# An output projection that takes over the rows, banks and splits of the expert stage before it

### Which function is being tuned?

```python
def reference(x, Wq, Wk, Wv, Wo, head_scales, gate_w, W, atoms, eaw, importance, mask_idx):
    # x: 8 x 512 x 512, 4096 tokens of 512 columns
    xn = layernorm(x)
    # attention: 8 heads, 2 key/value heads, DH = 64, rotary embedding, causal
    q, k, v = rope(xn @ Wq), rope(xn @ Wk), xn @ Wv
    out = softmax(mask(q @ k.T * DH ** -0.5)) @ v
    geo = softmax(mask(qp[..., :, None] * kp[..., None, :])) @ v   # qp, kp: 3 columns of q, k on fixed directions
    out = out + head_scales * (geo - out)
    s = out @ Wo
    # eight experts, the best two of each token; expert e's matrix is W.T plus a sparse delta
    top_w, top_idx = top_k(clip(xn @ gate_w.T, -50, 50), 2)
    rw = softmax(top_w)
    weighted = (softmax(eaw) @ atoms) * sigmoid(importance)
    rows, cols = mask_idx // H, mask_idx % H
    vals = einsum('tk,tks->ts', rw, weighted[top_idx])
    f = xn @ W.T + segment_sum((xn[:, cols] * vals).T, rows).T
    return x + s * silu(f)
```

### Which lines change?

The output stage uses the expert stage's buffers, banks and helpers: heads are loaded into XG, transposed into TB by the same rows_in, split by ScalarE (leading part) and VectorE (low part) into XGTH and XGTL, four tiles ahead, and multiplied into the four YB banks. The first four tiles of heads are loaded during the last eight expert tiles and transposed during the last four. Wo's leading part is made by ScalarE and its low part by VectorE in the middle of the expert stage (tile 36), into space outside the experts' matrices. Ten residual tiles are loaded at the head of the expert stage, and from then on each is loaded ten tiles ahead. All loops of both stages are unrolled, so that the small copies of an index or gate column (GI, FI, GG) fall away and the gather or the scaling reads the column itself. The row lists are taken at the top of the last attention step, and ScalarE's casts of the experts' matrices come ahead of its first splits of rows.

```diff
-        WT = keep("WT", [P, NC, C])
+        spreads = ExitStack()
+        WT = spreads.enter_context(nc.sbuf_tensor("WT", [P, NC, C], F32))
+        spreads.close()
+        WOH = keep("WOH", [P, NC, C], F32R)
...
-        AOL = rb("AOL", [P, NI, C])
+        last_heads = ExitStack()
+        AOL = last_heads.enter_context(nc.sbuf_tensor("AOL", [P, NI, C], F32))
+        last_heads.close()
+        WOL = rb("WOL", [P, NC, C], F32R)
...
         WOR = AOL
-        WOH = keep("WOH", [P, NC, C], F32R)
-        WOL = keep("WOL", [P, NC, C], F32R)
-        FI = [[keep(f"FI{k}{m}", [P, 1], I32) for m in range(TOPK)] for k in range(FS)]
         FY = [[keep(f"FY{k}{m}", [P, C]) for m in range(TOPK)] for k in range(FS)]
-        FX = [keep(f"FX{k}", [P, C]) for k in range(FS)]
-        FA = [keep(f"FA{k}", [P, C]) for k in range(FS)]
-        FATH = [keep(f"FATH{k}", [P, NC, P], F32R) for k in range(2)]
-        FATL = [keep(f"FATL{k}", [P, NC, P], F32R) for k in range(2)]
         FO = [keep(f"FO{k}", [P, C]) for k in range(FS)]
+        keep("rest_of_experts", [P, NC * E * C - 3 * FS * C])
+        FX += [keep(f"FX{k}", [P, C]) for k in range(len(FX), XS_AHEAD)]
...
-            with sp.Fori(0, NJ // 4) as q:
-                made = [sp.snap(q * 4 + (k + 5)) for k in range(4)]
-                row = [sp.snap(q * (4 * P) + k * P) for k in range(4)]
-                for k in range(4):
-                    sp.wait_ge(yg_made, made[k])
-                    sp.dma_start(y_d[bass.ds(row[k], P), :], YG[k % 2]).then_inc(y_out[k % 2], 16)
-
-            sp.wait_ge(yg_made, NJ + 4)
-            for k in range(FS):
-                sp.dma_start(FA[k][:], ao_d[k * P:(k + 1) * P, :]).then_inc(fa_in[k], 16)
-                sp.dma_start(FX[k][:], x_f[k * P:(k + 1) * P, :]).then_inc(fx_in[k], 16)
-            with sp.Fori(1, NT // FS) as q:
-                made = [sp.snap(q * FS + (k - FS + 1)) for k in range(FS)]
-                row = [sp.snap(q * (FS * P) + k * P) for k in range(FS)]
-                done = [sp.snap(q * (FS * P) + (k - FS) * P) for k in range(FS)]
-                for k in range(FS):
-
-                    sp.wait_ge(fa_read, made[k])
-                    sp.dma_start(FA[k][:], ao_d[bass.ds(row[k], P), :]).then_inc(fa_in[k], 16)
-
-                    sp.wait_ge(fo_made, made[k])
-                    sp.dma_start(out_f[bass.ds(done[k], P), :], FO[k][:]).then_inc(out_out[k], 16)
-                    sp.dma_start(FX[k][:], x_f[bass.ds(row[k], P), :]).then_inc(fx_in[k], 16)
-            for k in range(FS):
-                n = NT - FS + k
-                sp.wait_ge(fo_made, n + 1)
-                sp.dma_start(out_f[n * P:(n + 1) * P, :], FO[k][:]).then_inc(out_out[k], 16)
+            def load_residual(t):
+                sp.dma_start(FX[t % XS_AHEAD][:], x_f[t * P:(t + 1) * P, :]).then_inc(fx_in[t % XS_AHEAD], 16)
+
+            def load_heads(t):
+                sp.wait_ge(xg_read, NJ + t + 1)
+                sp.dma_start(XG[t % 4], ao_d[t * P:(t + 1) * P, :]).then_inc(fa_in[t % 4], 16)
+
+            for t in range(XS_AHEAD):
+                load_residual(t)
+            for j in range(NJ):
+                sp.wait_ge(yg_made, j + 5)
+                sp.dma_start(y_d[j * P:(j + 1) * P, :], YG[j % 2]).then_inc(y_out[j % 2], 16)
+                if j >= NJ - 8 and j < NJ - 4:
+                    load_heads(j - NJ + 8)
+
+            for t in range(NT):
+                if t + 4 < NT:
+                    load_heads(t + 4)
+                sp.wait_ge(fo_made, t + 1)
+                sp.dma_start(out_f[t * P:(t + 1) * P, :], FO[t % FS][:]).then_inc(out_out[t % FS], 16)
+                if t + XS_AHEAD < NT:
+                    load_residual(t + XS_AHEAD)
...
-            with pool.Fori(0, NJ // 4) as q:
-                for k in range(4):
-                    pool.wait_ge(xg_read, q * 4 + (k + 1))
-                    pool.tensor_copy(GI[k][:], TLI[:, bass.ds(q * 4 + k, 1)]).then_inc(gi_made, 1)
-                    pool.wait_ge(gi_made, q * 4 + (k + 1))
-                    pool.sem_inc(passed, 1)
-                    pool.indirect_dma_start(
-                        out=XG[k], out_offset=None, in_=xn_d,
-                        in_offset=bass.IndirectOffsetOnAxis(ap=GI[k][:, 0:1], axis=0)).then_inc(xg_in[k], 16)
+            for j in range(NJ):
+                pool.wait_ge(xg_read, j + 1)
+                pool.sem_inc(passed, 1)
+                pool.indirect_dma_start(
+                    out=XG[j % 4], out_offset=None, in_=xn_d,
+                    in_offset=bass.IndirectOffsetOnAxis(ap=TLI[:, j:j + 1], axis=0)).then_inc(xg_in[j % 4], 16)
 
             pool.wait_ge(posi_made, 1)
             for k in range(2):
                 pool.wait_ge(y_out[k], 16 * (NJ // 2 + 1))
-            with pool.Fori(0, NT // FS) as q:
-                for k in range(FS):
-                    pool.wait_ge(z_made, q * FS + (k + 1))
-                    for m in range(TOPK):
-                        pool.tensor_copy(FI[k][m][:], posi[:, bass.ds(q * FS + k, 1), m]).then_inc(fi_made, 1)
-                    pool.wait_ge(fi_made, q * (2 * FS) + 2 * (k + 1))
-                    pool.sem_inc(passed, 1)
-                    for m in range(TOPK):
-                        pool.indirect_dma_start(
-                            out=FY[k][m][:], out_offset=None, in_=y_d,
-                            in_offset=bass.IndirectOffsetOnAxis(ap=FI[k][m][:, 0:1], axis=0)).then_inc(fy_in[k], 16)
+            for t in range(NT):
+                pool.wait_ge(z_made, t + 1)
+                pool.sem_inc(passed, 1)
+                for m in range(TOPK):
+                    pool.indirect_dma_start(
+                        out=FY[t % FS][m][:], out_offset=None, in_=y_d,
+                        in_offset=bass.IndirectOffsetOnAxis(ap=posi[:, t, m:m + 1], axis=0)).then_inc(fy_in[t % FS], 16)
...
-            def gathered(q, k):
-
-                pe.wait_ge(xg_in[k], q * 16 + 16)
-                if not (isinstance(q, int) and q == 0):
-                    pe.wait_ge(xgt_made, q * 4 + (k - 3))
+            def rows_in(j):
+
+                k = j % 4
+                if j < NJ:
+                    pe.wait_ge(xg_in[k], 16 * (j // 4 + 1))
+                else:
+                    pe.wait_ge(fa_in[k], 16 * ((j - NJ) // 4 + 1))
+                if j >= 4:
+                    pe.wait_ge(xgt_made, j - 3)
                 for c in range(NC):
                     last = tr(TB[k][:, c * P:(c + 1) * P], XG[k][:, c * P:(c + 1) * P])
                 last.then_inc(xg_read, 1)
 
-            def expert(q, k):
-                j = q * 4 + k
-                e = pe.value_load(eji[0:1, j:j + 1] if isinstance(j, int) else eji[0:1, bass.ds(j, 1)],
-                                  min_val=0, max_val=E - 1)
+            def expert(j):
+                k = j % 4
+                e = pe.value_load(eji[0:1, j:j + 1], min_val=0, max_val=E - 1)
                 pe.wait_ge(dpl_made, e + 1)
-                pe.wait_ge(xgt_made, q * 4 + (k + 1))
-                pe.wait_ge(yg_made, q * 4 + (k + 1))
+                pe.wait_ge(xgt_made, j + 1)
+                pe.wait_ge(yg_made, j + 1)
                 dst = YB[k][:].rearrange("p (b j) -> p b j", j=J4)
 
                 for c in range(NC):
@@ -1018,48 +1004,31 @@
                     last = pe.matmul(dst, XGTL[k][:, c, :], hi, start=False, stop=c == NC - 1)
                 last.then_inc(y_full, 1)
 
-            for k in range(4):
-                gathered(0, k)
+            def out_project(t):
+                k = t % 4
+                pe.wait_ge(xgt_made, NJ + t + 1)
+                if t < 4:
+                    pe.wait_ge(yg_made, NJ + t + 1)
+                else:
+                    pe.wait_ge(sg_made, t - 3)
+                for c in range(NC):
+                    pe.matmul(YB[k][:], XGTH[k][:, c, :], WOH[:, c, :], start=c == 0, stop=False)
+                    pe.matmul(YB[k][:], XGTH[k][:, c, :], WOL[:, c, :], start=False, stop=False)
+                    last = pe.matmul(YB[k][:], XGTL[k][:, c, :], WOH[:, c, :], start=False, stop=c == NC - 1)
+                last.then_inc(s_full, 1)
+
+            for j in range(4):
+                rows_in(j)
             pe.wait_ge(l_made, NG * 8)
             pe.wait_ge(ao_made, NG)
-            with pe.Fori(0, NJ // 4 - 1) as q:
-                for k in range(4):
-                    expert(q, k)
-                    gathered(q + 1, k)
-            for k in range(4):
-                expert(NJ // 4 - 1, k)
-
-
-            pe.wait_ge(xgt_made, NJ)
-            pe.wait_ge(yg_made, NJ + 4)
+            for j in range(NJ):
+                expert(j)
+                rows_in(j + 4)
             pe.wait_ge(wo_made, 2)
-
-            def out_rows(q, k):
-                pe.wait_ge(fa_in[k], q * 16 + 16)
-                pe.wait_ge(fat_made, q * FS + (k + 1))
-                for c in range(NC):
```

(178 more changed lines are left out.)

### What did one profiled run look like?

One profiled execution on the slowest core, in us unless ns is written; L12 is line 12 of the kernel. 1 busy time (PEld: TensorE's weight loads), 2 busy tenths in 40 slices (PEclk: granted clock), 3 DMA queues, 4 the chain that ended last, 5 costly groups with the idle time before them and its releaser, 6 DMA issues.

```text
span 1158.8 us, 21261 instructions
## 1 busy us (share of the span) xinstructions
PE 1024.3 (88%) x6600; PEld 852.9 (74%) x6601; DVE 791.1 (68%) x1796; ACT 598.1 (52%) x1707; POOL 498.9 (43%) x547
## 2 busy tenths in 40 slices
PE   2777989989988988988888999988999999988998
PEld 2756777867877777777777788776888888866776
DVE  3594777766786786787787686758444444448888
ACT  2133887877766667576667788746111111102221
POOL 2042262352384374365365352417333333226663
PEclk9778999998999999999999999977999999989999
DMA  8101251241231132113112121434544454459997
GB/s 256 64 1 55 73 92 74 93 91 60 70 39 21 38 39 40 38 34 44 39 21 48 30 19 45 194 130 143 179 160 160 156 163 155 152 171 315 371 353 294
DMA packets 66410, 130.97 MB, mean 113 GB/s; under 512 B 13944, under 2 KB 23352, under 8 KB 65624
## 3 DMA queue, kind: packets, MB, share of 16 engines
q1 hardware_dynamic: 48752, 93.68, 26.1%
q0 software_dynamic: 17584, 36.33, 11.6%
HBM read 76.67 MB, written 53.31 MB: 112 GB/s over the span
## 4 chain that ended last, share of the span: by engine, by line
PE 47%; DVE 22%; ACT 16%; DMA 6%; issue 5%; POOL 2%; SPq 0%; POOLq 0%; DVEq 0%; ACTq 0%
PE O L836 5%; DVE PT L1407 5%; ACT PT L1123 5%; PE sg L1017 4%; PE sg L1016 4%; PE sg L1018 4%; PE work L711 4%; ACT GT L1134 4%; PE work L728 4%; DVE NM L1388 3%; PE cb L711 3%; PE work L729 3%; PE work L730 3%; DMA FY<-y_d,FI 3%; ACT CTS L1142 2%
## 5 line engine op out<-in xcount | busy, mean ns | idle before, releaser
L1123 ACT ACTIVATE PT<-sg,NM 128x512 f32<-128x512 f32 (+3 forms) x256 | 135.3, 539 | 165.1 <-DVE NM L1388 162.7
L836 PE MATMUL O<-V,CTS 128*128 128x64 f32 x1280 | 171.5, 274 | 0.0
L836 PEld LDWEIGHTS O<-V,CTS 128*128 128x128 f32 x1280 | 164.2, 196 | 2.5
L1407 DVE SCALAR_TENSOR_TENSOR PT<-GT,RR,PT 128x512 f32<-128x512 f32 (+3 forms) x256 | 163.4, 659 | 2.3
L615 POOL TENSOR_SCALAR KG<-KRX,onehot 24x512 fp32r<-24x512 f32 x64 | 112.6, 1759 | 91.9 <-PE sg L814 91.6
L1134 ACT ACTIVATE GT<-sg,NMG 128x512 f32<-128x512 f32 (+3 forms) x256 | 137.1, 549 | 4.7 <-PE sg L814 3.6
L1388 DVE TENSOR_REDUCE NM<-sg 128x1 f32<-128x512 f32 (+3 forms) x256 | 115.8, 473 | 28.6 <-PE sg L799 26.6
L598 POOL TENSOR_TENSOR rstd<-veps,mhalf 128x1 f32<-128x1 f32 x32 | 22.2, 694 | 229.3 <-DVE veps L1296 229.3
L711 PE MATMUL cb<-ident,PT 128*128 128x128 f32 x640 | 106.6, 283 | 8.6 <-DVE PT L1407 8.2
L797 PE MATMUL sg<-K,QT 128*128 128x512 f32 (+3 forms) x256 | 103.5, 405 | 11.9 <-ACT PT L1123 9.4
L1142 ACT ACTIVATE CTS<-cb 128x384 f32<-128x384 f32 (+1 forms) x192 | 105.4, 550 | 10.7 <-PE cb L711 10.7
(11 more groups left out here) (244 smaller groups left out, 2597.5 us busy)
## 6 DMA issues: line engine op xcount, KB each, us to landing
y_d<-YG SPq DMA_DIRECT2D x72, 256.0 KB, 2.0
xn_d<-XN SPq DMA_DIRECT2D x32, 256.0 KB
upd_d<-DP SPq DMA_DIRECT2D x16, 512.0 KB
DP<-upd_d SPq DMA_DIRECT2D x4, 2048.0 KB, 10.5
FA<-ao_d SPq DMA_DIRECT2D x32, 256.0 KB, 5.5
FX<-in_L_attn_x SPq DMA_DIRECT2D x32, 256.0 KB, 5.1
out<-FO SPq DMA_DIRECT2D x32, 256.0 KB, 4.6
X<-in_L_attn_x SPq DMA_DIRECT2D x28, 256.0 KB, 3.2
```

The lines of the kernel that those rows point to most:

```text
L836: last = pe.matmul(O[:, i, :], CTS[:, g % 2, o:o + P], V[:, n % 3, j, h // REP, :], start=j == 0, stop=j == i)
L1123: act.activation(PT[g % 2][:, OFF[i]:OFF[i] + w], SG[bank][:, at_:at_ + w], ACT.Exp, bias=NM[:, g % 2, i:i + 1], accum_out=LS[:, g % 2, 0, ...
L1407: dve.scalar_tensor_tensor(PT[g % 2][:, cols], GT[:, g % 2, cols], RR[:, g % 2, i:i + 1], PT[g % 2][:, cols], ALU.mult, ALU.add).then_inc( ...
```

### How long did it take before?

| quantity | value |
| --- | --- |
| median of 3 runs | 1160.76 us (1152.47 to 1164.94) |
| profiled execution, its own time | 1160.62 us |
| span in the trace | 1158.8 us |
| PE / DVE / ACT / POOL busy | 88% / 68% / 52% / 43% |
| mean granted TensorE clock | 0.958 |
| data moved by DMA | 130.97 MB, mean 113 GB/s |
| XG gathers issued by POOL, 72 | mean 1048 ns each |

### What was expected?

The prediction took the DMA engines to bound the output stage, with TensorE and VectorE nearly full. From 1160.8 us it took 17 for boundary and output stage and 3 for the entry: 1141 us, range 1131 to 1153.

### Faster or slower?

New time over old: 1.143, so slower.

| | before | after |
| --- | --- | --- |
| median | 1162.85 us (1152.47 to 1169.57, 4 runs) | 1330.31 us (1317.87 to 1335.69, 4 runs) |
| profiled execution, its own time; span | 1160.62; 1158.8 us | 1329.57; 1327.6 us |
| mean granted TensorE clock | 0.958 | 0.898 |

The kernel is slower: the ratio of after to before is 1.143 (95% interval 1.132 to 1.155).

What follows compares the result with a forecast made beforehand.

Steps and rivals of the forecast that it cites:

- the one on the output stage: Output stage: DMA engines bind; fourteen loads (3.7 MB, about 10 us) and one VectorE operation per tile leave it.
- The boundary: Between expert and output stages: TensorE goes on projecting into four banks while the first gather lands, some 4 us sooner.
- the entry: Start of the expert stage: row lists about 4 us sooner, first DPH cast by 778; 3 us in the sum.
- boundary and stage: Passage from expert to output stage plus the output stage itself: together 15 to 18 us, 17 in the sum.
- The rival named in the prediction: Output stage: instruction loads and deeper prefetch crowd DMA engines, 4 us per tile, near 1166 us; chance 0.04.

### Why was the prediction wrong?

I had forecast 1141 us, 20 us less than before; the kernel took 1330.31 us against 1162.85, 167 us more.

**The main cause is the order of SyncE's queue.** SyncE issues loads and stores in the order of its program (in the traced round a store at 1188.06, a residual at 1188.44, heads at 1188.92). The change issues the heads of tile t+4 only behind the wait for the finished tile t-1, while ScalarE and VectorE must split them before tile t can be finished. So each tile of the output stage contains a whole round, a ring that must close before the next tile can be finished: store and residual issued (0.9 us), heads landing (4.6), transposes (1.1), two halves of the split, sum of the expert rows, multiplication and residual added (about 3.3), 9.92 us in the traced round. From the first finished tile to the last the stage took 280.8 us (1043.6 to 1324.4), 9.06 us per tile, against 110.1 us (1045.5 to 1155.6) and 3.55 before. That is 170.7 us more. The 32 last additions of the stage, before and after (the last two numbers ahead of the shapes are the first and the last start):

```profile
L1769 DVE TENSOR_TENSOR FO<-FO,FX x32: 691/692/781, 1045.5 to 1155.6; 128x512 f32<-128x512 f32 x32
```
```profile
L1728 DVE TENSOR_TENSOR FO<-FO,FX x32: 691/692/695, 1043.6 to 1324.4; 128x512 f32<-128x512 f32 x32
```

With the heads issued four tiles earlier and nothing else altered, the changed kernel took 1147.42 us, 3.14 us per tile. With the split taken one tile later instead, SyncE's order left alone, it took 1215.84 us, 5.42 us per tile. With the same late order put into the kernel before, that kernel took 1414.23 us.

**The step that failed** is the one on the output stage. The prediction took the fourteen loads that leave the stage as volume (3.7 MB, 10 us at 370 GB/s) and set the time of a tile by the fullest engine, about 3.3 us. The count of transfers wasn't what failed: with the heads issued earlier the same transfers passed at 3.14 us per tile. But it asked only how many loads there are and not when each may start. "Four tiles ahead" was read off the transposes and the banks, and is true of them; SyncE's own lines, wait for tile t, store t, load residual, next heads, put the load less than one tile ahead of its use. The output stage had been priced at no wait for it; the transposes waited 129.8 us in all. A full set of buffers doesn't help when the queue that fills them stands behind the end of the pipeline. The diff had both lines.

**The boundary was right in kind, the entry is not shown.** The prediction gave 17 us to boundary and stage, and 3 to the entry, a sum that the ring hid. With the heads issued four tiles earlier they can be measured, in one trace each. From the last scaled expert tile to the start of the first residual add: 15.5 us before, 12.6 in the changed kernel, 13.3 with the heads earlier. From the first such add to the last: 110.1 before, 97.4 with the heads earlier. Boundary and stage thus gain 14.9 us where 17 were forecast.

At the entry the forecast was in times of the trace: the lists 4 us sooner than 774.81 and the first cast of DPH by 778. They came at 773.56 and 781.29, the cast only 0.5 us sooner than before, because it waits for the attention's last operation, behind which it now starts 0.6 us later instead of 4.3:

```profile
777.50 0.48 DVE L1417 SCALAR_TENSOR_TENSOR AOL<-O,hs,RL 128x256 f32<-128x256 f32 x1 [2.33 <-PE O L836]
```
```profile
781.29 1.91 ACT L1230 ACTIVATE DPH<-DP 128x2048 fp32r<-128x2048 f32 x1 [2.40 <-DVE AOL L1391]
```

That operation came at 777.50 before, at 780.71 in the changed kernel and at 781.88 with the heads earlier; why, no run shows. Counted from it, the last expert tile is scaled sooner, after 250.3 us in both, against 252.5 (777.50 to 1030.00), which is 2.2 us where 3 were forecast. On the trace's own time it is not: 1030.98 and 1032.13 against 1030.00. So the spans of the traces before and with the heads earlier differ by 12.8 us only, 1158.8 to 1146.0, while the medians, 1163.82 and 1147.42, differ by 16.4 of the 20 forecast. What was planned was worth having, and one misplaced load cost some ten times as much.

**The rival named in the prediction was wrong as well.** It had instruction loads and a deeper prefetch crowd the DMA engines, at 4 us per tile. Instruction traffic was 0.3% of the DMA engines' time before and after, the DMA share in the output stage was 0.41 instead of about 1, and with the heads issued earlier the same unrolled code ran at 3.14 us per tile. The wait that closes on itself, which did make the kernel slower, was not among the prediction's rivals.

**The granted clock followed, and did not lead.** TensorE was busy 11.5 of 20 us in the slow output stage, and its granted clock there was 0.66, so part of the time at 1.2 GHz. The four transposes of a tile took 1.13 us instead of the 0.60 to 0.66 that they took with the heads issued earlier, some 0.5 us of the 9.92. With the heads early the clock was 1.00 in the same stage. In the changed kernel it was still 1.00 from 1034 to 1038 us, TensorE was then busy 0.31 us of the next four, and from 1042 to 1050 us the clock was 0.50. The Trainium skill says in "TensorE: Matmul & The Clock Gate", section "What's actually happening", that the clock is set by how busy TensorE has been recently. The traces agree in that the low clock came after the waiting set in.

**A free buffer didn't start the load.** In the traced round the heads were issued at 1188.92, behind the store and the residual at 1188.06 and 1188.44, though the tile that had held their buffer was transposed by 1153.83, 35 us earlier. The Trainium skill says in "DMA: Bandwidth & Descriptors", section "Anatomy of one DMA — SWDGE (gpsimd) path", that DMA engines don't wait on semaphores, and that any such wait happens on the issuing sequencer before dispatch. The trace agrees for SyncE's loads: the wait for the finished tile stood in its program ahead of the load, and the DMA engines, at a share of 0.41, had room for it.

### What carries over to other kernels?

For every load, write down behind which wait its queue issues it, and ahead of which operation the engines need it; the tiles between those two points, and not the number of buffers, are its lead. If the lead is under one tile, the landing time is added to every tile. When loads and stores share a queue that issues them in program order, put the loads for later tiles ahead of the wait for the tile being stored. In this profile the ring shows as all engines partly idle, a DMA share that falls, and a chain that returns to the same operation once a tile by way of a store and a load.

### What did the runs show of the hardware that was not expected?

With the heads early, the output stage moved 401 to 402 GB/s at a DMA share of 1.04 to 1.05, where the kernel before had shown 358 to 378; over 1046 to 1140 us the two moved 371 and 358 GB/s. What lets them move more, no run shows. The median load of heads took 9.2 us to land, against 4.7 in the slow kernel. Issued four tiles earlier, loads of twice the landing time left TensorE only 5.7 us of waiting for heads. The products inside the ring of the old kernel with late heads cost more than at the full clock: seven of twelve took 0.43 us each in the traced round instead of 0.24, at a granted clock of 0.67 from 1080 to 1390 us. That is some 1.4 us of the 12.81 that the round took.
